# Node stage of a graph network in two transposes and two 128-column products per tile, with the input's moments taken inside the setup

### Which function is being tuned?

```python
def _layernorm(x, axis=-1, eps=1e-05):
    m = jnp.mean(x, axis=axis, keepdims=True)
    v = jnp.var(x, axis=axis, keepdims=True)
    return (x - m) / jnp.sqrt(v + eps)
...
r = edge_vector / (jnp.linalg.norm(edge_vector, axis=-1, keepdims=True) + 1e-12)
sh1 = SQ3 * r
x0, x1 = _split(atom_feature)                 # 64 scalars, 64 vectors of 3
s0, s1 = _lin(x0[src], x1[src], ls0, ls1)
h0, h1 = _fctp(s0, s1, sh1, t1_00, t1_11, t1_01, t1_10)
h0, h1 = _lin(h0, h1, lh0, lh1)
sc = jax.nn.leaky_relu(h0) @ lsc * INV_MUL
full = jnp.concatenate([sc, jnp.zeros((sc.shape[0], 3 * MUL), sc.dtype)], axis=-1)
act = jax.nn.softmax(full, axis=-1)
o0, o1 = _fctp(h0, h1, sh1, t2_00, t2_11, t2_01, t2_10)
msgs = act * jnp.concatenate([o0, o1.reshape(o1.shape[0], 3 * MUL)], axis=-1)
agg = jax.ops.segment_sum(msgs, dst, num_segments=atom_feature.shape[0])
return atom_feature + agg
...
x = x + _L0_gnn_ref(_layernorm(x, axis=-1), edge_attr_3, ...)
```

### Which lines change?

The load of X is issued with the edge loads, one block earlier. The statistics of the 25 tiles, their aggregation and the square root move from a block of their own into the setup, on VectorE between the copies that feed the walk's spread and the operations that read it; the reciprocal stands near the setup's end. In the node stage the 256 normalized values are transposed in two blocks of 128 columns where it was three (128, 64 and 64), copied out of PSUM in one operation where it was two, and multiplied by two 128x128 block-diagonal matrices where it was one of 128x128 and two of 64x64. The products lie in another order in the table row, and the two readers in the edge stage take them from there.

```diff
@@ -149,6 +149,7 @@
                 e.dma_start(k["dst_i"][:, :], d["dst_pt"]).then_inc(loaded, 16)
                 e.dma_start(k["src_i"][:, :], d["src_pt"]).then_inc(loaded, 16)
                 e.dma_start(k["attr"][:, :, :], d["attr_pt"]).then_inc(loaded, 16)
+                e.dma_start(k["X"][:, :, :], d["x"].rearrange("(n p) c -> p n c", p=P)).then_inc(k["x_in"], 16)
                 e.wait_ge(loaded, 64)
 
             @block.vector
@@ -318,18 +319,15 @@
         src_f = m.sb("src_f", [P, ET])
         vT = m.sb("vT", [P, 4, P])
         dst1 = m.sb("dst1", [P, 512])
-        w_in, x_in = m.sem("w_in"), m.sem("x_in")
+        w_in = m.sem("w_in")
+        stats, var, root = m.sb("stats", [P, NT, 6]), m.sb("var", [P, NT]), m.sb("root", [P, NT])
+        var_ok, root_ok = m.sem("var_ok"), m.sem("root_ok")
         made, iota_ok = m.sem("made"), m.sem("iota_ok")
         pe1, ev1, pe2, ev2, pe3, ev3 = (m.sem(n) for n in ("pe1", "ev1", "pe2", "ev2", "pe3", "ev3"))
         sq_ok, sqrt_ok, chain, walk, walk_pe = (m.sem(n) for n in ("sq_ok", "sqrt_ok", "chain", "walk", "walk_pe"))
         names = ["ls0T", "ls1T", "t00", "t11", "t01", "t10", "lh0", "lh1", "u00", "u11", "u01", "u10"]
         W = {n: w[:, i, :] for i, n in enumerate(names)}
         with nc.Block() as block:
-            @block.sync
-            def _(e):
-                e.dma_start(k["X"][:, :, :], d["x"].rearrange("(n p) c -> p n c", p=P)).then_inc(x_in, 16)
-                e.wait_ge(x_in, 16)
-
             @block.scalar
             def _(e):
                 for i, n in enumerate(names):
@@ -339,6 +337,8 @@
                 e.wait_ge(w_in, 14 * 16)
                 e.wait_ge(chain, 2)
                 e.activation(norm[:, :], norm2[:, :], ACT.Sqrt).then_inc(sqrt_ok, 1)
+                e.wait_ge(var_ok, 1)
+                e.activation(root[:, :], var[:, :], ACT.Sqrt).then_inc(root_ok, 1)
 
             @block.gpsimd
             def _(e):
@@ -348,6 +348,7 @@
                 e.memset(last_row[:, :], 0.0).then_inc(made, 1)
                 e.memset(wt[:, :, :], 0.0).then_inc(made, 1)
                 e.memset(k["blockww"][:, :], 0.0).then_inc(made, 1)
+                e.memset(k["blockqw"][:, :], 0.0).then_inc(made, 1)
                 e.wait_ge(made, 2)
                 e.affine_select(out=k["ident"][:, :], in_=k["ident"][:, :], compare_op=ALU.not_equal, fill=1.0,
                                 base=0, pattern=[[-1, P]], channel_multiplier=1).then_inc(made, 1)
@@ -383,7 +384,7 @@
 
                 e.wait_ge(walk_pe, 1)
                 e.wait_ge(iota_ok, 1)
-                e.wait_ge(made, 7)
+                e.wait_ge(made, 8)
                 link(e.scalar_tensor_tensor(ends[:, :], ps_r[:, 0:ET], 1.0, k["iota"][:, 0:ET], ALU.add, ALU.add))
                 for c in range(4):
                     link(e.tensor_scalar(hit[:, :], ends[:, :], step_tile[:, c:c + 1], 0.0, ALU.is_le, ALU.add,
@@ -408,6 +409,14 @@
                     link(e.tensor_copy(dT[0:w, c, :], ps_d[0:w, c * P:(c + 1) * P]))
                     link(e.tensor_copy(vT[0:w, c, :], ps_v[0:w, c * P:(c + 1) * P]))
                 e.engine_nop().then_inc(walk, 1)
+                e.wait_ge(k["x_in"], 16)
+                for i in range(NT):
+                    x = e.bn_stats(stats[:, i, :], k["X"][:, i, :])
+                link(x)
+                for i in range(NT):
+                    x = e.bn_aggr(k["mv"][:, i, :], stats[:, i, :])
+                link(x)
+                e.tensor_scalar_add(var[:, :], k["mv"][:, :, 1], 1e-5).then_inc(var_ok, 1)
                 e.wait_ge(walk_pe, 4)
                 link(e.scalar_tensor_tensor(k["dstep"][:, :], nbase[:, :], -float(P), ps_k[:, :], ALU.mult, ALU.add))
                 link(e.tensor_copy(k["src_s"][:, :], ps_z[:, :]))
@@ -429,9 +438,12 @@
                 e.tensor_scalar_mul(k["WH"][:, 64:128], ps_o[:, 0:64], -0.01)
                 e.tensor_scalar_mul(k["WO"][:, 0:64], ps_o[:, 64:128], TP)
                 e.tensor_scalar_mul(k["WO"][:, 64:128], ps_o[:, 128:192], SQ3 * TP)
-                e.tensor_scalar_mul(k["WQ"][:, :], ps_o[0:64, 192:256], SQ3 * TP)
+                e.tensor_scalar_mul(k["blockqw"][0:64, 0:64], ps_o[0:64, 192:256], SQ3 * TP)
+                e.tensor_scalar_mul(k["blockqw"][64:128, 64:128], ps_o[64:128, 256:320], TP)
                 e.tensor_scalar_mul(k["blockww"][0:64, 0:64], ps_o[0:64, 256:320], TP)
                 e.tensor_scalar_mul(k["blockww"][64:128, 64:128], ps_o[64:128, 256:320], TP)
+                e.wait_ge(root_ok, 1)
+                e.reciprocal(k["rstd"][:, :], root[:, :])
                 e.wait_ge(w_in, 14 * 16)
                 e.memset(k["LSC2"][:, 64:SC0], 0.0)
                 e.tensor_scalar_mul(k["LSC2"][0:64, 0:64], k["LSC2"][0:64, 0:64], -C)
@@ -524,7 +536,7 @@
     with ExitStack() as ctx:
         m = Mem(nc, ctx, "nodes0")
         row = m.sb("row", [P, RB, T0W])
-        tt = m.sb("tt", [P, 2, 384])
+        tt = m.sb("tt", [P, 2, 2 * P])
         ps_t = m.ps("ps_t", [P, 2, 512])
         ps_y = m.ps("ps_y", [P, 2, 512])
         normed, added, t_ps, t_sb, y_ps, y_sb = (m.sem(n) for n in ("normed", "added", "t_ps", "t_sb", "y_ps", "y_sb"))
@@ -555,9 +567,9 @@
                 def inputs(i, j):
                     e.wait_ge(normed, i * 2 + 2)
                     wait(e, t_sb, i - 1)
-                    e.transpose(ps_t[:, j % 2, 0:128], row[:, j, 64:192], k["ident"][:, :])
-                    e.transpose(ps_t[0:64, j % 2, 128:256], row[:, j, 192:256], k["ident"][:, :])
-                    e.transpose(ps_t[0:64, j % 2, 256:384], row[:, j, 0:64], k["ident"][:, :]).then_inc(t_ps, 1)
+                    for c in range(2):
+                        x = e.transpose(ps_t[:, j % 2, c * P:(c + 1) * P], row[:, j, c * P:(c + 1) * P], k["ident"][:, :])
+                    x.then_inc(t_ps, 1)
 
                 def body(i, j, it):
 
@@ -566,9 +578,8 @@
                     e.wait_ge(t_sb, i + 1)
                     wait(e, y_sb, i - 1)
                     b = j % 2
-                    e.matmul(ps_y[:, b, 0:128], tt[:, b, 0:128], k["blockww"][:, :], start=True, stop=True)
-                    e.matmul(ps_y[:, b, 128:192], tt[0:64, b, 128:256], k["blockww"][0:64, 0:64], start=True, stop=True)
-                    e.matmul(ps_y[:, b, 192:256], tt[0:64, b, 256:384], k["WQ"][:, :], start=True, stop=True).then_inc(y_ps, 1)
+                    e.matmul(ps_y[:, b, 0:P], tt[:, b, 0:P], k["blockqw"][:, :], start=True, stop=True)
+                    e.matmul(ps_y[:, b, P:2 * P], tt[:, b, P:2 * P], k["blockww"][:, :], start=True, stop=True).then_inc(y_ps, 1)
                 inputs(0, 0)
                 turns(body, bufs=RB, un=RB)(e)
 
@@ -577,8 +588,7 @@
                 def inputs(i, b):
                     e.wait_ge(t_ps, i + 1)
                     wait(e, y_ps, i - 1)
-                    e.activation(tt[:, b, 0:128], ps_t[:, b, 0:128], ACT.Copy)
-                    e.activation(tt[0:64, b, 128:384], ps_t[0:64, b, 128:384], ACT.Copy).then_inc(t_sb, 1)
+                    e.activation(tt[:, b, :], ps_t[:, b, 0:2 * P], ACT.Copy).then_inc(t_sb, 1)
 
                 def body(i, j, it):
                     if not is_last(i):
@@ -724,7 +734,7 @@
                     e.wait_ge(p_ps, g + 1)
                     wait(e, m0_ok, g)
                     for t in range(GT):
-                        x = e.scalar_tensor_tensor(o0[:, t, :], G[:, b % GB, t, 448:512], cols(k["s2"], g * GT + t, 1), four(ps_p[b % 2])[:, t, 0:64],
+                        x = e.scalar_tensor_tensor(o0[:, t, :], G[:, b % GB, t, 256:320], cols(k["s2"], g * GT + t, 1), four(ps_p[b % 2])[:, t, 0:64],
                                                    ALU.mult, ALU.add)
                     x.then_inc(o0_ok, 1)
 
@@ -896,7 +906,7 @@
 
                     e.wait_ge(enr_ok, g + 1)
                     for t in range(GT):
-                        x = e.activation(ring[:, b * GT + t, D:RW], G[:, b % GB, t, 256:448], ACT.Identity, scale=enr[:, b % 2, t:t + 1])
+                        x = e.activation(ring[:, b * GT + t, D:RW], G[:, b % GB, t, 320:512], ACT.Identity, scale=enr[:, b % 2, t:t + 1])
                     x.then_inc(u_ok, 1)
 
                 def crossed(g, b):
@@ -2026,7 +2036,7 @@
 def build(nc, d):
     with ExitStack() as ctx:
         m = Mem(nc, ctx, "k")
-        k = {"zeroed": m.sem("zeroed"), "zeroed_more": m.sem("zeroed_more")}
+        k = {"x_in": m.sem("x_in"), "zeroed": m.sem("zeroed"), "zeroed_more": m.sem("zeroed_more")}
         for name, shape, dt in (("X", [P, NT, D], F32), ("iota", [P, 512], F32), ("ident", [P, P], F32),
                                 ("src_i", [P, ET], I32),
                                 ("walk_n", [1, 512], I32), ("walk_slot", [1, 512], I32), ("src_s", [P, 512], I32), ("key", [P, 512], F32),
@@ -2036,7 +2046,7 @@
         k["mvf"] = k["mv"][:, :, :].rearrange("p n a -> p (n a)")
         with ExitStack() as c0:
             m0 = Mem(nc, c0, "l0")
```

(3 more changed lines are left out.)

### Where does the old version spend its time?

How to read it: one execution, slowest core, us unless ns; L and a number is a source line. 1 busy time by engine, 2 the same in 40 slices (tenths; PEclk the granted TensorE clock), 3 DMA queues, 4 the chain that set the end, 5 groups by cost and what they waited for, 6 DMA issues and landing times. The chain is left out here.

```text
span 2085.8 us, 37260 instructions
## 1 busy us (share of the span) xinstructions
PE 1649.0 (79%) x8640; PEld 1333.6 (64%) x8641; DVE 1548.4 (74%) x3887; ACT 1091.0 (52%) x3875; POOL 1165.7 (56%) x1226
## 2 busy tenths in 40 slices
PE   1678999999999999676768788888777774439997
PEld 0466787787878788553446566666565653439996
DVE  4636888999999898774358999999999986522222
ACT  0137888888988898241035444444444424414443
POOL 0018888787887787001047776766777721534444
PEclk9557999999999999887889999999999995569999
DMA  2035555555555554073966655666656644337884
GB/s 91 31 120 156 150 157 153 152 160 157 157 158 155 152 161 133 1 228 117 323 190 199 187 172 170 178 179 178 178 170 175 175 134 139 113 115 208 214 211 121
DMA packets 141817, 329.51 MB, mean 158 GB/s; under 512 B 20811, under 2 KB 61804, under 8 KB 141510
## 3 DMA queue, kind: packets, MB, share of 16 engines
q0 software_dynamic: 80624, 246.10, 41.9%
q1 hardware_dynamic: 59894, 81.29, 12.6%
q10 hardware_dynamic: 1120, 0.23, 0.1%
HBM read 267.62 MB, written 61.00 MB: 158 GB/s over the span
## 5 line engine op out<-in xcount | busy, mean ns | idle before, releaser
L1298 POOL DMA_INDIRECT att_G<-vq,k_src_s x424 | 451.4, 1065 | 199.4 <-issue 114.0
L673 POOL DMA_INDIRECT edges_G<-tab,k_src_i x400 | 402.6, 1007 | 242.8 <-SPq L656 131.5
L1466 PE MATMUL att_ps_a<-att_G,k_X 128*128 128x264 f32 x848 | 231.7, 420 | 74.7 <-DVE att_G L1373 74.7
L804 PE MATMUL edges_ps_a<-edges_ring,edges_hot 128*128 x848 | 255.6, 383 | 2.2 <-DVE edges_hot L617 2.2
L1466 PEld LDWEIGHTS att_ps_a<-att_G,k_X 128*128 128x128 f32 x848 | 162.7, 201 | 119.9 <-DVE att_G L1373 92.5
L1427 PE MATMUL att_ps_k<-l_K,att_hotT 128*128 x848 | 210.6, 392 | 23.8 <-DVE att_G L1315 14.7
L805 PE MATMUL edges_ps_a<-edges_ring,edges_hot 128*128 x848 | 207.1, 326 | 0.0
L750 DVE TENSOR_TENSOR l_acc<-l_acc,edges_ps_a 128x256 f32 x424 | 174.7, 412 | 40.2 <-PE edges_ps_a L805 34.4
L1502 ACT ACTIVATE att_hotT<-att_ps_t 128x512 f32<-128x512 f32 x106 | 63.3, 597 | 265.3 <-PE att_ps_t L1419 265.3
L1382 DVE TENSOR_TENSOR l_acc<-l_acc,att_ps_a 128x264 f32 x424 | 177.6, 419 | 20.3 <-DVE l_acc L1382 12.5
L1427 PEld LDWEIGHTS att_ps_k<-l_K,att_hotT 128*128 128x128 f32 x848 | 156.5, 195 | 51.8 <-issue 33.8
(11 more groups left out here) (364 smaller groups left out, 3672.3 us busy)
## 6 DMA issues: line engine op xcount, KB each, us to landing
l_acc<-in_W SPq DMA_DIRECT2D x56, 512.0 KB, 4.0
xg<-l_acc POOLq DMA_DIRECT2D x5, 3354.0 KB, 33.3
xg<-l_acc SPq DMA_DIRECT2D x3, 3354.0 KB, 24.3
l_acc<-xg SPq DMA_DIRECT2D x56, 129.0 KB, 3.8
att_G<-vq,k_src_s POOLq DMA_INDIRECT x424, 3.7
tab<-nodes_row SPq DMA_DIRECT2D x25, 256.0 KB, 2.0
edges_G<-tab,k_src_i POOLq DMA_INDIRECT x400, 3.6
vq<-qkv_row SPq DMA_DIRECT2D x25, 256.0 KB, 7.4
```

The costliest lines, as they stand in the source:

```text
L673: e.indirect_dma_start(out=G[:, b, j, :], out_offset=None, in_=d["tab0"], in_offset=bass.IndirectOffsetOnAxis(ap=cols(k["src_i"], g * GT + ...
L804: e.matmul(ps_a[j][:, 0:D], hot[:, b % 2, j, :], cols(flat, slot, D), start=True, stop=False)
L1298: e.indirect_dma_start(out=G[:, (g % NB) * GT + j, :], out_offset=None, in_=d["vq"], in_offset=bass.IndirectOffsetOnAxis(ap=k["src_s"][:, ...
L1466: e.matmul(ps_a[s % 4][:, 0:A], hot[:, g % 12, j, :], G[:, (g % NB) * GT + j, 0:A], start=True, stop=True).then_inc(sum_ps, 1)
```

### How long did it take before?

| | |
|---|---|
| median of 3 executions | 2086.26 us (2082.03 to 2088.21) |
| the profiled execution: time, span | 2087.82 us, 2085.8 us |
| mean granted clock of TensorE, whole span | 0.902 |
| share of the span: PE, DVE, ACT, POOL | 79%, 74%, 52%, 56% |
| granted clock, 0 to 40 us, 85 to 180 us, 180 to 260 us | 1.00, 0.50, 1.00 |
| PE instructions in 170 to 180 us and in 190 to 200 us | 27 and 57 |
| ScalarE's wait in the setup for the last weight load (L341) | 2.54 us |
| first product of the node stage's last tile; first gather of the edge stage | 142.49 us; 148.46 us |

### What happened to the run time?

Change in run time: -1.8%.

The kernel after takes 2048.07 us (median of 4, 2047.1 to 2049.73) against 2086.56 us: 0.9818 of the time before, with a 95% interval of 0.9804 to 0.9833, 38.5 us less. The forecast was 2057 us in a range of 2045 to 2071.

What follows compares the result with a forecast made beforehand. Early stages were taken to run one after another behind barriers, the node stage bound by TensorE at a clock of 0.50. Terms 11 + 17 + 2 = 30 us gave 2056 us; predicted 2057, range 2045 to 2071.

Steps and rivals of the forecast that it cites:

- the moments block: Ahead of the node stage: its statistics move into VectorE's 10.45 us wait for the walk's spread, 11 us less.
- the node stage: Bound by TensorE: a tile's turn falls from 2.30 to about 1.6 us, over 25 tiles 17 us less.
- the earlier load of X: Setup: DMA rings are left to the small weights, for whose last one ScalarE waited 2.5 us; 2 us less.
- the clock in the edge stage: It rose to 1.00 some 30 us into that stage; up to 13 us given back, or as much won.
- passes seem to cost by their number: TensorE, per tile: weight load and moving rows set the cost; two transposes 0.46 us, four product passes 1.1 us.
- The strongest rival: Edge stage: clock stays at half for some 80 us more, costing about 40 us, giving 2096 us; chance of slower 0.03.

### Why was the prediction right, and which term was mis-sized?

**Direction and range: right.** A gain of 30 us was forecast, by three terms (11 for the moments block, 17 for the node stage, 2 for the earlier load of X), and 38.5 us was measured: 2048.1 us lies inside 2045 to 2071, nearer its low end. (The terms add up to 2056 us; the forecast was given as 2057.) That the range held is in part luck: the node stage brought 29 us where 17 was forecast, and the other two terms together 10 where 13 was. The width of the range was meant for the clock in the edge stage, and it had to cover the 12 us that the node stage's term was short.

**The main cause.** The change takes the 64-row products out of the node stage. They, and three passes more (nine where it is six now), made a tile's turn on TensorE 2.30 us at a granted clock of 0.50. Without them a turn takes 1.27 us at the same clock, the clock then rises to 1.00 six microseconds into the stage, and VectorE's 1.13 us a tile is the limit. The stage shrank from 63.1 to 33.8 us, 29 of the 38.5 us. By an estimate from these turns, 25 x (2.30 - 1.27) = 26 us of it come from the shorter turn at the same clock and 25 x (1.27 - 1.13) = 3.5 us from the clock. With the node stage's part alone the kernel took 2053.1 us against 2084.9. With nothing but the two small products run over 128 rows (zeros in the added ones, the same nine passes a tile) it took 2054.2 us against 2084.9, and the stage 34.3 us. There the clock carries more: 25 x (2.30 - 1.81) = 12 us from the turn and, with 1.14 us a tile at the limit, about 17 us from the clock.

**The term that was mis-sized: the node stage, by "passes seem to cost by their number".** The forecast divided the turn of 2.30 us into three transposes of 0.23 and six product passes of 0.27 us and kept those averages, so that two transposes and four passes made 1.6 us and the stage 17 us shorter; it was 29 us. The 0.27 was an average over two kinds of passes. In the kernel before, the pair of passes ahead of the first 64-row product took 0.57 us to the next start (104.02 to 104.59), and the two 64-row pairs 0.48 and 0.56 us; in the kernel after a pair takes 0.43, though it is 128 columns wide. And in the kernel before, ahead of each first 64-row load, the weight queue sat idle 0.22 us with no releaser but "issue". The timeline of the kernel before, from that load to the next tile:

```profile
104.59 0.50 PEld L570 LDWEIGHTS nodes_ps_y<-l_blockww,nodes_tt 64*128 64x128 f32 x2 [0.22 <-issue]
104.59 0.69 PE L570 MATMUL nodes_ps_y<-l_blockww,nodes_tt 64*128 64x64 f32 x2
...
105.07 0.63 PE L571 MATMUL nodes_ps_y<-l_WQ,nodes_tt 64*128 64x64 f32 x2
...
105.63 0.47 PE L558 MATMUL nodes_ps_t<-k_ident,nodes_row 128*128 128x128 f32 x1
```

With all rows in use a turn of nine passes took 1.81 us, so 0.49 us a tile lay in the 64-row products and 0.54 us in the number of passes. Once the clock had risen the second half was of no use, since VectorE had become the limit: the stage took 33.8 us with six passes a tile, 34.3 with nine.

The Trainium skill says, in "TensorEngine Tiling (Array Packing)", section Key Properties, that changing the tiling mode drains TensorE. The traces agree: a product of 8 columns on 64 rows between two full ones lengthened the turn by 0.83 us at the low clock, with that 0.22 us of idle weight queue ahead of it. They show it for a change of rows only: in the kernel with all products on 128 rows the transposes go from 128 columns of the array to 64, and the passes still start 0.21 us apart.

**The clock.** The forecast left it as spread, and tied it to the moment in the edge stage at which it had risen, with fuller products as what might bring that earlier. It rose in the node stage. What stands ahead of the stage is not the cause: the old stage stayed at 0.50 behind the shortened setup (57.2 of 58 us busy), and the new one rose to 1.00 behind the old setup. It is not the busy share either: 58.0 of 59 us before gave 0.50, as the stretch shows (busy time and count of PE, PEld, DVE, ACT and POOL, then PEclk, DMA share and GB/s):

```profile
86.00:145.00 59.00, 58.00 (x225) 47.14 (x225) 28.21 (x99) 23.07 (x75) 0.00 (x0) 0.50 0.28 108
```

With both small products on all rows it rose. With one of them left on 64 rows (median 2077.6 us against 2086.2) it did not in the profiled execution, and neither did it in that of the kernel after with the 8-column product added (median 2067.5 us against 2083.0). The Trainium skill, "TensorE: Matmul & The Clock Gate", Part 1, says that the clock is throttled by default and that activity releases it. Four of the eight profiles agree, with 1.00 some four to six us after the stage's first matmul; in the other four PE counted as busy for 98% or more of 52 to 59 us and the clock stayed at 0.50, so the busy share of a profile does not tell whether it will rise.

What stays open is which property of a 64-row product holds the clock down: the rows left idle, or the drains at the change of shape, or only the longer turn for about the same work (the profiles that stayed at 0.50 had turns of 2.10 to 2.30 us, those that rose 1.81 or less). In the profile with the 8-column product added all the useful passes had their 128 rows and the clock stayed low, which speaks against the idle rows. No run varied one without the others. And a 64-row product does not hold it down every time: an execution with the 8-column product took 2049.1 us at a mean granted clock of 0.924 over the span, as the kernel after does, and one with a single 64-row product left took 2065.8 us.

**The moments block: right.** The block that took the input's statistics was to vanish into VectorE's 10.45 us wait in the setup and save 11 us. With this done and X loaded at its old place the node stage began at 74.29 us where it had begun at 85.36, 11.1 us earlier; the statistics fit into the wait and left 0.35 us of it (0.27 us in the kernel after). The timed effect of the moved statistics and the early load with the old node stage (2077.4 us against 2084.9) is not clear of its interval.

**The early load of X: wrong in sign, small.** It was to save 2 us. It did remove the 2.5 us wait for the last small weight, but the setup's first VectorE operation moved from 14.89 to 18.80 us: VectorE's idle time ahead of it, 5.38 us before, is 8.58 us, with the DMA engines at work for X in that stretch (353 GB/s from 10 to 15 us, 5 before). With X loaded late again the setup began at 14.71 us and the node stage 1.3 us earlier than in the kernel after; in the timed runs (0.9815 against 0.9818) it can't be seen. A likely reason is that the engines' instruction fetches waited behind X's packets, and the DMA records agree with it: the three packets of the instruction queue between the blocks lie at 11.6 to 12.6 us (two) and 13.6 to 14.6 us in the kernel before, at 14.6 to 15.6 us (two) and 17.6 to 18.6 us in the kernel after, and the setup starts behind the third in both. No run varied the fetches by themselves, so the cause is not shown beyond this order in time.

**The strongest rival** of the forecast, a clock that stays low for 80 us more of edge work, did not come: the low stretch at the edge stage's start lasted 31 us, as before.

### What carries over to other kernels?

On TensorE, look at the shapes in a turn before counting its passes: pad a small product to all 128 rows with zeros, or pair it with another into a block-diagonal one, wherever it stands between full ones, and read the start-to-start spacing of each kind of pass, not the average of the turn. A stage whose PE is busy all the time at a clock of 0.50 deserves that look first. Look at all of them: with one of the two small products left on 64 rows the kernel gained 8.5 us where it gained 31 with none. Once the turn is below the next engine's time per tile, fewer passes bring nothing more.

### What did the runs show of the hardware that was not expected?

At a granted clock of 0.50 a tile's turn on TensorE took 2.30 us with two 64-row products, 2.20 with one, 1.81 with none and the same nine passes, 1.27 with six full passes, and 2.10 with a 64-row product of only 8 columns added to these. The clock went with it: 1.00 some four to six microseconds after the stage's first matmul for 1.81 and 1.27 us, 0.50 to its end in the profiled executions of the others, though PE was busy 98% of the time or more in all of those.

A load of 3.2 MB that was still running at a block's end went with a later start of the next block: 18.80 us where it was 14.89, with the packets of the instruction queue 3 to 4 us later as well.
